# A two-layer image block on one core: reordered TensorE stream in the second stage

## The edit

TensorE: the first column transform stands directly behind the row gate, ahead of the statistics, and the nyquist column comes later, behind the arguments 2 and 3. Fills 0 to 3 run in a row behind the weight map, alternating between pair 2 and pair 0 (as do 4 and 5); the constant, the column gate, the group sums and the frequency turn follow them. The first row transform waits for the last fill's copy, not for the two pad copies. ScalarE: the first square stands between the sigmoids, and the two square roots stand between the copies of the fills, the column gate, group sums and frequencies behind the fourth. VectorE: the normalised quarters are written in two pairs, each as soon as its part of the tile buffer has been read, between the multiplications; a second column of `MEAN` keeps the offset.

```diff
 
 
-ARG_ROWS = [0, 1, 3, 2]
+ARG_ROWS = [0, 3, 1, 2]
 PAIRS = HEADS // 2
 TURN = P + 9 * NG
-FILL_PAIRS = [2, 0, 2, 0, 1, 2]
+FILL_PAIRS = [2, 0, 2, 0, 2, 0]
 TURN_FILLS = [(0, 6), (6, 6), (12, 6), (18, 6), (24, 6), (30, 2)]
 
...
         RS = carve(64)
         CS = carve(64)
-        MEAN = carve(1)
+        MEAN = carve(2)
         FRL = carve(GC)
         EDGE = carve(6)
...
         tensor_turn = steps("tensor_turn", [f"a{k}" for k in range(len(TURN_FILLS))])
         scalar_turn = steps("scalar_turn", [f"{n}{k}" for k in range(len(TURN_FILLS)) for n in "ta"] + ["pad0", "pad1"])
-        tensor_spectrum = steps("tensor_spectrum", [f"b{k}" for k in range(4)] + ["nyq"]
-                                + [f"d{k}" for k in range(4)] + ["t"])
-        scalar_spectrum = steps("scalar_spectrum", [f"b{k}" for k in range(4)] + ["nyq"]
-                                + [f"d{k}" for k in range(4)] + ["gsum", "fm", "fmap"])
+        tensor_spectrum = steps("tensor_spectrum", [f"b{k}" for k in range(4)]
+                                + ["d0", "nyq", "d1", "d2", "d3"] + ["t"])
+        scalar_spectrum = steps("scalar_spectrum", [f"b{k}" for k in range(4)]
+                                + ["d0", "nyq", "d1", "d2", "d3"] + ["gsum", "fm", "fmap"])
         scalar_root = steps("scalar_root", ["root0", "root1"])
-        vector_spectrum = steps("vector_spectrum", ["nyq"] + [f"d{k}" for k in range(4)] + ["sum0", "sum1"])
+        vector_spectrum = steps("vector_spectrum", ["d0", "d1", "nyq", "d2", "d3", "sum0", "sum1"])
         tensor_back = steps("tensor_back", ["wmap", "gsum", "fmap"] + [f"arg{q}" for q in range(4)])
         vector_back = steps("vector_back", ["wmap", "mean"] + [f"mul{q}" for q in range(4)])
...
                                    src[:, :, :, 0:P].rearrange("p a h (q e) -> p a h q e", e=2),
                                    ACT.Copy).then_inc(scalar_turn.done(f"a{k}"), 1)
-                    if k == 3 and before is not None:
-                        frequencies(before)
-                    if k == 1:
+                    if k == 0 and before is not None:
+                        root(before, 0)
+                    if k == 1 and before is not None:
+                        root(before, 1)
+                    if k == 3:
                         gate_columns(i, u)
                         if before is not None:
                             group_sums(before)
+                            frequencies(before)
                     if k == 4 and before is not None:
                         frequency_map(before)
...
 
             def root(i, s):
-                act.wait_ge(vector_spectrum.sem, vector_spectrum.at(i, f"d{2 * s + 1}"))
+                act.wait_ge(vector_spectrum.sem, vector_spectrum.at(i, "d3" if s else "nyq"))
                 part_ = MAG[:, :, 16 * s:16 * s + 16, :].rearrange("p j n k -> p j (n k)")
                 act.activation(part_, part_, ACT.Sqrt).then_inc(scalar_root.done(f"root{s}"), 1)
...
                     sigmoid(i - 1, 0)
                     sigmoid(i - 1, 1)
-                nyquist(i)
+                squares(i, 0)
                 if back:
                     sigmoid(i - 1, 2)
                     sigmoid(i - 1, 3)
+                nyquist(i)
                 gate_stats(i, new)
-                for k in range(3):
+                for k in range(1, 4):
                     squares(i, k)
-                root(i, 0)
-                squares(i, 3)
-                root(i, 1)
                 if new:
                     turned(i + 1, 1 - u, i)
                 else:
+                    root(i, 0)
+                    root(i, 1)
                     group_sums(i)
                     frequencies(i)
...
                 dve.wait_ge(pool_front.sem, pool_front.at(i, "rstd"))
                 if begun(i - 2):
-                    dve.wait_ge(vector_back.sem, vector_back.at(i - 2, "mul3"))
+                    dve.wait_ge(vector_back.sem, vector_back.at(i - 2, "mean"))
                 dve.scalar_tensor_tensor(par[:, 7:8], par[:, 2:3], -1.0, par[:, 6:7], op0=ALU.mult,
                                          op1=ALU.mult).then_inc(vector_front.done("shift"), 1)
...
                 dve.tensor_scalar(par[:, 8:9], par[:, 6:7], 1.0 / 64, None, ALU.mult).then_inc(vector_front.done("r64"), 1)
                 dve.tensor_scalar(par[:, 9:10], par[:, 5:6], 2.0, 1.0, ALU.mult, ALU.add).then_inc(vector_front.done("offset"), 1)
-                for q in (0, 3, 1, 2):
+
+            def normalise_quarters(i, u, quarters):
+                par = PAR[u]
+                dve.wait_ge(vector_front.sem, vector_front.at(i, "shift"))
+                for q in quarters:
+                    if begun(i - 2):
+                        dve.wait_ge(vector_back.sem, vector_back.at(i - 2, f"mul{ARG_ROWS.index(q)}"))
                     dve.tensor_scalar(natural_rows(X[u], q), XS[:, q * 1024:q * 1024 + 1024].rearrange("p (h w) -> p h w", w=64),
                                       par[:, 6:7], par[:, 7:8], ALU.mult, ALU.add).then_inc(vector_front.done(f"gx{q}"), 1)
...
                     if begun(i - 1):
                         dve.wait_ge(vector_out.sem, vector_out.at(i - 1, "mean3"))
-                    dve.tensor_copy(MEAN, PAR[u][:, 2:3]).then_inc(vector_back.done("mean"), 1)
+                    dve.tensor_copy(MEAN, PAR[u][:, 2:10:7]).then_inc(vector_back.done("mean"), 1)
+                dve.wait_ge(vector_back.sem, vector_back.at(i, "mean"))
                 dve.wait_ge(scalar_back.sem, scalar_back.at(i, f"sig{q}"))
 
                 r = ARG_ROWS[q]
                 dve.scalar_tensor_tensor(SIG[r].rearrange("p (h w) -> p h w", w=64),
-                                         SIG[r].rearrange("p (h w) -> p h w", w=64), PAR[u][:, 9:10], natural_rows(X[u], r),
+                                         SIG[r].rearrange("p (h w) -> p h w", w=64), MEAN[:, 1:2], natural_rows(X[u], r),
                                          op0=ALU.add, op1=ALU.mult).then_inc(vector_back.done(f"mul{q}"), 1)
 
...
                 dve.wait_ge(vector_back.sem, vector_back.at(i, f"mul{q}"))
                 r = ARG_ROWS[q]
-                dve.tensor_scalar(SIG[r], SIG[r], 0.5, MEAN, ALU.mult,
+                dve.tensor_scalar(SIG[r], SIG[r], 0.5, MEAN[:, 0:1], ALU.mult,
                                   ALU.add).then_inc(vector_out.done(f"mean{q}"), 1)
 
...
                 if new:
                     variance(i + 1, 1 - u)
+                squares(i, 0)
+                if new:
+                    normalise(i + 1, 1 - u)
+                    normalise_quarters(i + 1, 1 - u, (0, 3))
                 gate_small(i)
                 if back:
                     multiply(i - 1, 1 - u, 2)
+                squares(i, 1)
+                if back:
                     multiply(i - 1, 1 - u, 3)
+                if new:
+                    normalise_quarters(i + 1, 1 - u, (1, 2))
                 nyquist(i)
-                squares(i, 0)
-                squares(i, 1)
-                if new:
-                    normalise(i + 1, 1 - u)
                 squares(i, 2)
                 squares(i, 3)
...
             variance(0, 0)
             normalise(0, 0)
+            normalise_quarters(0, 0, (0, 3))
+            normalise_quarters(0, 0, (1, 2))
             column_sums(0, 0)
             filter_mean(0, 0)
...
                 if q > 0:
                     pe.wait_ge(vector_front.sem, vector_front.at(i, f"add{q - 1}"))
+                elif begun(i - 1):
+                    pe.wait_ge(scalar_turn.sem, scalar_turn.at(i - 1, "pad1"))
 
                 for e in range(2):
...
                     if begun(i - 1):
                         pe.wait_ge(scalar_spectrum.sem, scalar_spectrum.at(i - 1, "d3"))
-                elif k == 4:
-                    if begun(i - 1):
-                        pe.wait_ge(scalar_spectrum.sem, scalar_spectrum.at(i - 1, "gsum"))
                 else:
                     pe.wait_ge(vector_front.sem, vector_front.at(i, "gx2"))
-                    pe.wait_ge(scalar_turn.sem, scalar_turn.at(i, f"a{2 if k == 5 else k - 2}"))
+                    pe.wait_ge(scalar_turn.sem, scalar_turn.at(i, f"a{k - 2}"))
                 c0, n = TURN_FILLS[k]
                 for c in range(n):
...
 
             def row_transform(i, k):
-                if k == 0:
-                    pe.wait_ge(scalar_turn.sem, scalar_turn.at(i, "pad1"))
-                elif k >= 2:
+                if k < 2:
+                    pe.wait_ge(scalar_turn.sem, scalar_turn.at(i, "pad1" if k else "a5"))
+                else:
                     pe.wait_ge(scalar_spectrum.sem, scalar_spectrum.at(i, f"b{k - 2}"))
                 for c in range(8):
...
 
             def nyquist(i):
-                pe.wait_ge(scalar_spectrum.sem, scalar_spectrum.at(i, "b3"))
+                pe.wait_ge(scalar_spectrum.sem, scalar_spectrum.at(i, "d0"))
                 for part, w, t in ((0, NSIN, O_SIN), (1, COS, E_SIN)):
```

(29 more changed lines are left out.)

## The program it belongs to

```python
x = x + L1(_gn(x))
# L1, with gx = the normalised x, one image and 32 channels at a time:
hw    = w1 @ concat(gx.mean(axis=3), gx.mean(axis=2)) + b1
gated = gx * sigmoid(hw[:, :h]) * sigmoid(hw[:, h:])
x1    = (gated - mean) / sqrt(var + EPS) * gamma + beta
x2    = w_pw @ depthwise3x3(gx, w_dw) + b_pw
freq_mag = abs(rfft2(gx, norm='ortho'))
fmap     = bilinear_resize(freq_mag.mean(axis=-1), 64, 64)
freq     = fmap * w_fp.sum(axis=1) + b_fp
s1, s2   = softmax(x1.mean(axis=(-2, -1))), softmax(x2.mean(axis=(-2, -1)))
weights  = sum_c(s1 * x2) + sum_c(s2 * x1) + freq
out      = gx * sigmoid(weights)
```

## Baseline

| what | value |
|---|---|
| profiled execution, its own time | 6919.25 us |
| its span | 6917.4 us |
| TensorE (PE) busy | 6153.7 us, 89% |
| VectorE (DVE) busy | 5361.0 us, 78% |
| ScalarE (ACT) busy | 5144.1 us, 74% |
| GpSimd (POOL) busy | 1087.0 us, 16% |
| stretch 3000 to 5000 us: PE busy, granted clock | 1877.79 us, 0.93 |

### Profiler output for the unedited kernel

The page is one execution under the profiler, slowest core; times in us unless marked ns, Lnnn a source line. Parts: engine busy times, 40 slices in busy tenths (PEclk is TensorE's granted clock), DMA queues, the critical chain, the costliest instruction groups (busy, mean ns, idle before and its releaser), DMA issues.

```text
span 6917.4 us, 141133 instructions
## 1 busy us (share of the span) xinstructions
PE 6153.7 (89%) x46582; PEld 4951.3 (72%) x46582; DVE 5361.0 (78%) x10321; ACT 5144.1 (74%) x7335; POOL 1087.0 (16%) x554
## 2 busy tenths in 40 slices
PE   1888886599999999999999999999999999999998
PEld 1666662377777777777777777777777777777776
DVE  3777755588888888888888888888888888888887
ACT  5888851277777777777777777777777777777776
POOL 7999941200000000000000000000000000000000
PEclk8888888899999999999999999999999999999998
DMA  7888832333333333333333333333333333333332
GB/s 287 299 301 299 298 122 97 138 103 114 114 114 114 114 114 114 114 114 114 114 114 114 114 114 114 114 114 114 114 114 114 114 114 114 114 114 114 114 114 95
DMA packets 529058, 945.37 MB, mean 137 GB/s; under 512 B 380944, under 2 KB 414832, under 8 KB 496240
## 3 DMA queue, kind: packets, MB, share of 16 engines
q1 hardware_dynamic: 495616, 936.28, 38.5%
q10 hardware_dynamic: 33280, 8.39, 0.5%
q0 software_dynamic: 112, 0.05, 0.0%
HBM read 622.70 MB, written 321.91 MB: 137 GB/s over the span
## 4 chain that ended last, share of the span: by engine, by line
issue 56%; PE 17%; DVE 11%; POOL 11%; ACT 4%; DMA 1%; DVEq 0%; POOLq 0%; SPq 0%; ACTq 0%
POOL arena L516 8%; PE pair L1728 5%; DVE arena L1191 3%; PE pair L1769 2%; PE pair L1805 2%; DVE arena L1289 2%; PE pair L1795 2%; DVE arena L1225 1%; PE pair L1841 1%; DVE arena L1372 1%; PE pair L1827 1%; DVE arena L1346 1%; ACT arena L792 1%; POOL arena L520 1%; ACT arena L769 1%
## 5 line engine op out<-in xcount | busy, mean ns | idle before, releaser
L1728 PE MATMUL pair<-turn,arena 128*128 128x164 f32 x8192 | 1262.0, 307 | 4.9 <-DVE arena L1225 3.5
L1728 PEld LDWEIGHTS pair<-turn,arena 128*128 128x128 f32 x8192 | 1153.5, 190 | 123.2 <-issue 109.3
L1795 PEld LDWEIGHTS pair<-arena,dft_col 64*128 64x128 f32 x8192 | 932.0, 227 | 337.6 <-issue 183.0
L1795 PE MATMUL pair<-arena,dft_col 64*128 64x256 f32 (+1 forms) x8192 | 1132.5, 441 | 3.6 <-ACT arena L792 2.6
L1769 PE MATMUL pair<-dft_row,arena 128*128 128x128 f32 x8192 | 1031.2, 279 | 114.9 <-ACT arena L764 114.9
L1769 PEld LDWEIGHTS pair<-dft_row,arena 128*128 128x128 f32 x8192 | 954.3, 192 | 133.3 <-ACT arena L764 125.8
L1191 DVE SCALAR_TENSOR_TENSOR arena<-arena,pair 128x1024 f32<-128x1024 f32 x512 | 624.5, 1220 | 421.3 <-PE pair L1701 410.2
L552 POOL TENSOR_TENSOR arena<-arena 128x1 f32<-128x1 f32 x128 | 70.4, 550 | 4329.7 <-DVE arena L1208 4329.7
L769 ACT ACTIVATE arena<-pair 128x1024 f32<-128x1024 f32 x512 | 517.0, 1010 | 276.1 <-PE pair L1769 276.1
L714 ACT ACTIVATE arena<-arena 128x1024 bf16<-128x1024 f32 x512 | 583.2, 1139 | 178.8 <-DVE arena L1191 178.8
L1289 DVE TENSOR_TENSOR arena<-arena 128x1024 f32<-128x1024 f32 x512 | 677.3, 1323 | 17.0 <-DVE arena L1283 0.2
(11 more groups left out here) (233 smaller groups left out, 9946.2 us busy)
## 6 DMA issues: line engine op xcount, KB each, us to landing
arena<-in_x SPq DMA_DIRECT2D x256, 2048.0 KB, 7.7
out<-arena SPq DMA_DIRECT2D x512, 512.0 KB, 4.1
arena<-low SPq DMA_DIRECT2D x768, 68.0 KB, 2.5
low<-arena SPq DMA_DIRECT2D x96, 256.0 KB, 2.0
map_turn<-arena SPq DMA_DIRECT2D x256, 64.0 KB, 1.5
arena<-map_turn SPq DMA_DIRECT2D x1024, 16.0 KB
col_sums<-arena ACTq DMA_DIRECT2D x32, 256.0 KB, 3.9
arena<-col_sums SPq DMA_DIRECT2D x128, 64.0 KB, 3.8
```

The costliest lines, as they stand in the source:

```text
L1728: ins = mm(at_, X[u][:, (c0 + c) * P:(c0 + c + 1) * P], turn[:, :], start=True, stop=True)
L1795: ins = mm(dst[:, :, low_:32], dft_col[s, w], AH[s, 8 * k:8 * k + 8, t, 0:32 - low_], start=(low_ == 0), stop=(low_ == 1))
```

## Measured

Run time went down by 2.4%.

The changed kernel took 6756.41 us (median of 4 runs, 6750.05 to 6772.25), the kernel before 6925.07 us beside it. The ratio is 0.9759, 95% interval 0.9742 to 0.9777: faster by 168.7 us, or about 1.3 us for each of 128 tiles. The profiled execution's span was 6757.2 us.

What follows compares the result with a forecast made beforehand. The prediction took TensorE to bound the second stage, hanging on ScalarE's copies near the tile's end. Savings less added waits came to 0.3 us a tile, times 127 about 40 us: 6880 us, range 6780 to 6955.

Steps and rivals of the forecast that it cites:

- The wait before the statistics is filled, and with it the clock's fall goes: TensorE's 0.49 us wait before the statistics: a column transform fills it, removing the clock's fall (0.64 of full speed over 4 us).
- The column transforms at full speed take 6.9 us: TensorE's four column transforms: 8.49 us before, 6.9 at full speed, so column work would end about 2 us earlier.
- The weight map waits for the second square, near 4022.2: TensorE's weight map: waits for ScalarE's second square, ending near 4022.2, so fills start only about 1.1 us earlier.
- Fill 3 cannot start before about 4031.0: TensorE's fill 3: held until about 4031.0 by ScalarE's root and table load (1.28 + 1.09 us) between copies.
- The pointwise product comes as before: VectorE's chain behind the constant (near 4033.2): sums 2.41 us, filter mean 2.2 us, pointwise product near 4038.4, unchanged.
- 0.3 us a tile: Net saving per second-stage tile: next row transform near 4040.95 instead of 4041.25; times 127, about 40 us.
- The way to the other side: Second stage: clock still falls, late constant and roots between copies cost 0.25 us a tile net, about 6957 us; slower 0.28.

## Looking back

### Why the prediction was right in direction and wrong in size

The main cause. Two of TensorE's fills were moved ahead of the constant, into the time in which VectorE works out the weights that the constant needs. After the constant, 7.71 us remain to the next tile instead of 11.37 (0.43 of this is the shorter wait for ScalarE's copies), while the constant itself comes only 2.2 us later (33.92 instead of 31.71 us into the tile): a tile of 41.63 us instead of 43.08. With those two fills alone put back behind the group sums, the changed kernel took 7195.18 us instead of 6756.41, and TensorE stood 2.79 us idle in front of the constant; in the tile read, about 1.7 us of the loss was the clock, which fell in that wait. Two things had to come with it. VectorE had to write the normalised quarters early: with its old order put back, fill 0 waited 2.18 us and the kernel took 7075.97 us. And TensorE's clock had to hold: with the statistics put back ahead of the first column transform, it was at half for nearly 14 us in most tiles and the kernel took 7396.69 us. Neither half is the gain alone. The clock made TensorE's work shorter, 38.9 us a tile instead of 40.7, and the new order let this come out as time and not as waiting.

- "The wait before the statistics is filled, and with it the clock's fall goes": right in the main. The clock was 0.92 before and 0.99 after in the second stage; 30 of 127 tiles kept a fall. As the cause of the gain it was half a truth. Four unread matmuls in the same wait gave the kernel before the same 0.99 and 6918.4 us, a ratio of 0.9993. There, VectorE's unbroken work up to the weights held most tiles at 43.1 us, and TensorE only arrived early and stood. In the new order the same clock is worth hundreds of microseconds. In the Trainium skill, TensorE: Matmul & The Clock Gate, section "HAM oscillation — how this bites in real kernels", a like effect is told for a wait on a DMA that returns in every step of a loop and makes each step start at the slow clock. This case's traces show it for a wait of 0.49 us on ScalarE: with the statistics and their wait put back in front, column transform 0 took 3.73 us instead of 1.97. It did not follow every time: in seven tiles of the same kernel that transform kept its 1.97 us.
- "The column transforms at full speed take 6.9 us": they took 1.97 + 5.35 = 7.3 us. A small miss, against the gain.
- "The weight map waits for the second square, near 4022.2": the mechanism was right (0.29 us of waiting for exactly that), the time was not. That is 24.0 us into the tile, which began at 3998.17; measured were 23.25. The forecast is what comes out if ScalarE's 3.62 us square starts later by the whole first square (1.03 us) that now stands ahead of it. It started 18.57 us into the tile, only 0.33 later than before (18.24): among other things ScalarE had stood 0.24 us for VectorE there, and the two sigmoids ahead of it took 2.12 us instead of 2.34. So the fills began 1.9 us earlier than before, where 1.1 had been forecast.
- "Fill 3 cannot start before about 4031.0": again the right releaser (0.73 us for the copy), but 32.14 us into the tile, not 32.8. The table load and root took 1.28 + 1.08 us as read. The 0.7 us is the weight map's error, carried on.
- "The pointwise product comes as before": it came 39.09 us into the tile, 1.1 us earlier than before (40.20). From fill 3 to the next row transform 9.95 us had been forecast; it took 9.49. The last copy released the row transform, and the pads no longer did.
- The step that failed is therefore the sum, "0.3 us a tile". What moved and what waits for what was right; two terms were too long, 0.69 us up to fill 3 (the end of the second square, carried on) and 0.46 us behind it. Together they are the 1.15 us between the forecast tile of 42.78 us and the measured 41.63. A saving of 0.3 us is less than the error of the terms that it was added up from, so the right direction was in part luck. The forecast also took a tile of 43.08 us as the kernel before, with only "somewhat more" for others; the mean was 43.30, and where the clock stayed low longest, a tile took up to 43.8. The mean went from 43.30 to 42.01, and 1.3 us x 127 is 165 us, where I had said 40.
- The way to the other side, "the clock still falls", was sized at a net loss of 0.25 us a tile. The kernel with the statistics first is that case: its mean tile was 47.28 us, 4.0 above the kernel before and 5.3 above the changed one. In the changed kernel itself the 30 tiles with a fall took 43.1 us; in the one of these that I read the clock fell ahead of the first column transform, which took 3.32 us instead of 1.97.

My explanation behind the result, "full clock plus fills in a row suffices", fell as well: the fills moved and four matmuls added to the kernel before gave 7039.02 us, because the fills' data and their copies came too late and VectorE then stood 3.14 us for the constant. The column transform moved forward alone did not pay either (6979.89 us): TensorE then waited 1.84 us for the quarters, and in half of the tiles the clock fell there.

What stays open. The roots' new place on ScalarE was not tested apart. The first row transform's new wait was not either, but the traces bound it: every kernel with the old wait and all four fills ahead of the constant took 8.16 us from the constant to the next row transform, every one with the new wait and the same fills 7.7. And it is not settled why the clock fell at the first row transform in 22 of 128 tiles when only the fills were moved (up to 3.68 us for it instead of 2.05), and in none of the kernel before.

### What to carry to other kernels

Where one engine waits for a long chain on another, look at what stands behind that wait in its own stream: independent work there should go in front, but only together with the producers that make it ready, or the wait merely changes sides. Judge a low TensorE clock by whether TensorE sets the end of that stretch: measure it by filling the wait with work that nobody reads, and expect that a clock that was worth nothing can become decisive once the other engine's chain is out of the way. Filling one wait can open another behind it: look at where the engine stands next. And compare a forecast gain with the error of its sum; here 0.3 us a tile was forecast from a chain that was off by 1.15 us.

### What the runs showed of the hardware

Behind a wait of 0.49 us in a thin stretch of TensorE (arguments on 32 rows, row sums into 32 columns, the row gate) the clock was at half for nearly 14 us in one order, in the tile shown; in seven other tiles of the same kernel the column transform behind that wait kept its 1.97 us. In the kernel before the fall lasted 3.4 and 6.8 us in two neighbouring tiles (from windows of 2 us), whose lengths differ by 0.05 us; others of its tiles took up to 43.77 us. With the column transform moved into that wait, and nothing else, TensorE stood 1.84 us ahead of the fills instead; fills 0 and 1 then took 6.39, 5.28 or 3.79 us in neighbouring tiles, and the kernel was 0.8% slower. About 1.1 us of unread full-array matmuls kept the clock at 0.99, and the time stayed as it was (ratio 0.9993). ScalarE's first root began 1.30 us after its table load began (4042.22 and 4040.92), and the copies that followed needed no further load.
